# Query projections of pairs 3 to 7 in three float32r passes, with the parts made on ScalarE and VectorE

### What is the reference?

```python
def attention(h, wq, wk, wv, wo):            # h = rmsnorm(layernorm(x)), 256 features
    q = (h @ wq).reshape(b, s, 32, 64)       # 32 query heads
    k = (h @ wk).reshape(b, s, 8, 64)        # 8 key and value heads
    v = (h @ wv).reshape(b, s, 8, 64)
    scores = einsum('bhqd,bhkd->bhqk', q, k) / sqrt(64)
    attn = softmax(where(causal, scores, min))
    return einsum('bhqk,bhkd->bhqd', attn, v) @ wo
h = x + attention(rmsnorm(x, ln1_w), wq, wk, wv, wo)
return h + moe(rmsnorm(h, ln2_w), gate_w, w1, w2, w3)
```

### What was edited?

Pairs 0 to 2 are projected as before. For pairs 3 to 7 the weights of a pair (128x512) and, once, the activations (128x512) are split into a high part, copied by ScalarE into float32r, and a low part, which VectorE makes by a subtraction. The low part of the weights is written over the weights. Each of the 4 products of a projection becomes three matmuls (`product3`). The activations are split before the first copy of keys on ScalarE and after `xn` on VectorE. The weights of pair 3 are split ahead of the loop, those of pair `j + 4` in iteration `j`.

```diff
     def project_q(self, pe, j):
         wait_after(pe, self.q_taken, j)
         wait_after(pe, self.ptb_copied, 2 * (j - 3) + 2)
+        if j >= self.PARTED:
+            pe.wait_ge(self.q_los, j - self.PARTED + 2)
         for i in range(2):
             for k in range(KH):
-                mm = nc.tensor.matmul(self.ps_q[:, i], self.wq(2 * j + i)[:, k * P:(k + 1) * P], self.hn[:, k], start=k == 0, stop=k == KH - 1)
+                if j >= self.PARTED:
+                    f = slice(k * P, (k + 1) * P)
+                    mm = product3(nc, self.ps_q[:, i], self.wq_hi[:, j % 2, i, f], self.wq_lo(j)[:, i, f], self.hn_hi[:, k], self.hn_lo[:, k], k == 0, k == KH - 1)
+                else:
+                    mm = nc.tensor.matmul(self.ps_q[:, i], self.wq(2 * j + i)[:, k * P:(k + 1) * P], self.hn[:, k], start=k == 0, stop=k == KH - 1)
...
+    def part_hn_hi(self, act):
+        self.nc.scalar.activation(self.hn_hi, self.hn[:], ACT.Copy).then_inc(self.q_his, 1)
+
+    def part_hn_lo(self, dve):
+        dve.wait_ge(self.q_his, 1)
+        self.nc.vector.tensor_tensor(self.hn_lo, self.hn[:], self.hn_hi.bitcast(F32), ALU.subtract).then_inc(self.q_los, 1)
+
+    def part_wq_hi(self, act, j):
+        self.loaded_q(act, j)
+        if j - 2 >= self.PARTED:
+            act.wait_ge(self.q_made, j - 1)
+        self.nc.scalar.activation(self.wq_hi[:, j % 2], self.pair_q(j), ACT.Copy).then_inc(self.q_his, 1)
+
+    def part_wq_lo(self, dve, j):
+        self.loaded_q(dve, j)
+        dve.wait_ge(self.q_his, j - self.PARTED + 2)
+        self.nc.vector.tensor_tensor(self.wq_lo(j), self.pair_q(j), self.wq_hi[:, j % 2].bitcast(F32), ALU.subtract).then_inc(self.q_los, 1)
...
# ScalarE
+        act.wait_ge(hn_taken2, 1)
+        act.wait_ge(hn_taken, 1)
+        a.part_hn_hi(act)
         take_k(0)
         take_k(1)
...
         take_values(0)
         a.take_q(act, 2)
+        a.part_wq_hi(act, a.PARTED)
         for j in range(a.NP):
             a.take_pt_a(act, 2 * j)
+            if j + 4 < a.NP:
+                a.part_wq_hi(act, j + 4)
...
# VectorE
+        a.part_hn_lo(dve)
         dve.wait_ge(ld_small, 16)
...
         a.mask_scores(dve, 1)
         a.normalize(dve, 0)
+        a.part_wq_lo(dve, a.PARTED)
         for j in range(a.NP):
             a.take_pt_b(dve, 2 * j)
             a.normalize(dve, 2 * j + 1)
...
             if j + 1 < a.NP:
                 a.mask_scores(dve, 2 * j + 3)
                 a.normalize(dve, 2 * j + 2)
+            if j + 4 < a.NP:
+                a.part_wq_lo(dve, j + 4)
```

More of the change, by code:

```diff
@@ L571, with __init__ @@
     QS, OS = 3, 2
-    def __init__(self, nc, sb, sem, chain, banks, hn, wq, wo, k_t, v_tok, ident, mask, memory):
-        self.chain = chain
+    PARTED = 3
+    def __init__(self, nc, sb, sem, chain, banks, hn, wq, wo, k_t, v_tok, ident, mask, memory, parts, loaded_q, pair_q):
+        self.chain, self.loaded_q, self.pair_q = chain, loaded_q, pair_q
+        self.hn_hi, self.hn_lo, self.wq_hi, self.wq_lo = (parts[s] for s in ("hn_hi", "hn_lo", "wq_hi", "wq_lo"))
         self.nc, self.hn, self.wq, self.wo, self.k_t, self.v_tok, self.ident, self.mask = nc, hn, wq, wo, k_t, v_tok, ident, mask
@@ L586, in __init__ @@
         (self.q_made, self.q_taken, self.s_made, self.nb_made, self.exp_made, self.p_made,
-         self.ta_made, self.tb_made, self.pta_copied, self.ptb_copied, self.o_made, self.o_taken, self.wo_made) = (
+         self.ta_made, self.tb_made, self.pta_copied, self.ptb_copied, self.o_made, self.o_taken, self.wo_made, self.q_his, self.q_los) = (
             sem(s) for s in ("q_made", "q_taken", "s_made", "nb_made", "exp_made", "p_made",
-                             "ta_made", "tb_made", "pta_copied", "ptb_copied", "o_made", "o_taken", "wo_made"))
+                             "ta_made", "tb_made", "pta_copied", "ptb_copied", "o_made", "o_taken", "wo_made", "q_his", "q_los"))
         self.parts = [(h, slice(0, 2 * P), slice(2 * h * P, 2 * (h + 1) * P)) for h in range(2)]
@@ L767, in attention_part, with wq_pair @@
     rooted2 = sem("rooted2")
-    a = Attention(nc, sb, sem, chain, banks, hn_t, wq, wo, k_t, v_tok, ident, k["mask"], k["aside"])
+    def wq_pair(source, j):
+        first = Experts0.FREE * Experts0.WP + lent.index(("wq_tiles", 2 * j // UNITS)) * RW + 2 * j % UNITS * KH * P
+        return source[:, first:first + 2 * KH * P].rearrange("p (u n) -> p u n", u=2)
+    a = Attention(nc, sb, sem, chain, banks, hn_t, wq, wo, k_t, v_tok, ident, k["mask"], k["aside"],
+                  {"hn_hi": k["q_parts"][0], "hn_lo": k["q_parts"][1], "wq_hi": k["q_parts"][2], "wq_lo": lambda j: wq_pair(k["raw_parts"], j)},
+                  lambda eng, j: loaded(eng, "wq_tiles", 2 * j // UNITS), lambda j: wq_pair(k["raw"], j))
     router = Router(nc, sb, sem, chain, "r0", banks[:, 1], t_t, slice(0, T), k["gw0"], k["lower0"], k["w_router"], X0, TOP0, True)
@@ L1027, in vector_program @@
         op.then_inc(xn_made, 1)
+        dve.wait_ge(hn_taken, 1)
+        dve.wait_ge(hn_taken2, 1)
+        a.part_hn_lo(dve)
         dve.wait_ge(ld_small, 16)
@@ L2656, in program @@
         with ExitStack() as part:
+            k["raw_parts"] = tiles_in(part, "at")("raw_parts", [P, (Experts0.DEEP - 1) * Experts0.ROOM], F32R)[:]
+        with ExitStack() as part:
             sb_parts = tiles_in(part, "w1")
@@ L2699, in program @@
             k["spared"], k["parted"] = sem0("spared"), sem0("parted")
+            with ExitStack() as part:
+                sb_parts = tiles_in(part, "at")
+                k["q_parts"] = [sb_parts(s, shape, F32R)[:] for s, shape in (("hn_hi", [P, KH, T]), ("hn_lo", [P, KH, T]), ("wq_hi", [P, 2, 2, KH * P]))]
             gate_s, cx = sb0("gate_s", [P, NE0, T]), sb0("conv_x", [P, NE0, T])
```

### What does the profiler show before the change?

One profiled execution on the slowest core, in us unless ns is written; L12 is line 12 of the kernel. 1 busy time (PEld: TensorE's weight loads), 2 busy tenths in 40 slices (PEclk: granted clock), 3 DMA queues, 4 the chain that ended last, 5 costly groups with the idle time before them and its releaser, 6 DMA issues.

```text
span 237.6 us, 5528 instructions; the slowest of 8 cores (236.3 to 237.6 us)
## 1 busy us (share of the span) xinstructions
PE 227.3 (96%) x2086; PEld 161.5 (68%) x2086; DVE 141.5 (60%) x483; ACT 129.7 (55%) x334; POOL 3.4 (1%) x14
## 2 busy tenths in 40 slices
PE   8899989999999999989999989999989999999994
PEld 7677657787765787657665645666787766569683
DVE  2336786766676358897246228241664899994471
ACT  2438777587667679554331334112649787764240
POOL 1000000000000000000000003000000000000000
PEclk9999999999999999999999999999999999999999
DMA  5999999999430150894199989999799780000000
GB/s 140 264 288 286 303 327 347 317 349 327 178 132 4 38 182 3 162 302 160 43 286 308 343 261 300 340 344 310 268 299 303 257 177 3 0 0 3 4 3 29
DMA packets 13799, 47.45 MB, mean 200 GB/s; under 512 B 1336, under 2 KB 6856, under 8 KB 12744
## 3 DMA queue, kind: packets, MB, share of 16 engines
q1 hardware_dynamic: 13480, 46.45, 63.0%
q10 hardware_dynamic: 288, 0.59, 0.8%
HBM read 46.86 MB, written 0.17 MB: 198 GB/s over the span
## 4 chain that ended last, share of the span: by engine, by line
PE 82%; DVE 9%; ACT 3%; issue 3%; DMA 2%; DVEq 0%; ACTq 0%
PE banks L1274 15%; PE banks L1299 7%; PE banks L612 5%; PE banks L621 5%; PE banks L2249 4%; PE banks L665 3%; PE banks L2214 3%; PE banks L633 3%; PE banks L87 3%; PE banks L643 2%; PE banks L1286 2%; PE banks L2060 2%; DMA k_x_res<-in_x 2%; PE banks L2069 2%; PE banks L848 2%
## 5 line engine op out<-in xcount | busy, mean ns | idle before, releaser
L1274 PE MATMUL banks<-k_raw,l_kv 128*32 128x256 f32 (+1 forms) x640 | 36.8, 381 | 0.0
L679 ACT ACTIVATE k_raw<-k_raw,at_nb 128x256 f32<-128x256 f32 (+1 forms) x64 | 28.2, 444 | 14.2 <-DVE at_nb L702 14.2
L1274 PEld LDWEIGHTS banks<-k_raw,l_kv 128*32 128x32 f32 x640 | 19.6, 110 | 14.5 <-issue 2.5
L1384 DVE TENSOR_TENSOR x_x_g<-l_kv,banks 128x256 f32<-128x256 f32 x20 | 8.3, 419 | 29.3 <-ACT l_kv L1359 29.3
L1359 ACT ACTIVATE l_kv<-banks 128x256 f32<-128x256 f32 x20 | 7.7, 384 | 26.5 <-PE banks L1274 26.4
L702 DVE CUSTOM_DVE_ANT_0 k_raw<-banks,k_small 128x256 f32<-128x256 f32 (+1 forms) x64 | 18.9, 352 | 4.3 <-PE banks L635 4.3
L1299 PE MATMUL banks<-k_raw,x_x_g_t 128*32 128x256 f32 (+1 forms) x320 | 19.1, 379 | 0.0
L718 DVE COPY at_pt_b<-banks 128x256 f32<-128x256 f32 x16 | 6.8, 424 | 17.0 <-PE banks L653 17.0
L712 DVE TENSOR_SCALAR k_raw<-k_raw,at_ri 128x256 f32<-128x256 f32 (+1 forms) x64 | 16.1, 316 | 0.6
L612 PE MATMUL banks<-at_hn_t,k_raw 128*128 128x256 f32 x64 | 15.3, 382 | 0.6 <-DVE at_pt_b L718 0.6
L1299 PEld LDWEIGHTS banks<-k_raw,x_x_g_t 128*32 128x32 f32 x320 | 10.3, 110 | 6.7
(11 more groups left out here) (381 smaller groups left out, 453.4 us busy)
## 6 DMA issues: line engine op xcount, KB each, us to landing
k_raw<-in_x_w SPq DMA_DIRECT2D x32, 768.0 KB, 15.5
k_raw<-in_x_w SPq DMA_DIRECT2D x6, 1088.0 KB, 12.5
k_raw<-in_wq_tiles SPq DMA_DIRECT2D x4, 512.0 KB, 12.6
k_raw<-in_x_w SPq DMA_DIRECT2D x2, 960.0 KB, 13.9
k_raw<-in_wo_tiles SPq DMA_DIRECT2D x3, 512.0 KB, 12.5
k_raw<-in_in_w SPq DMA_DIRECT2D x1, 1344.0 KB, 12.2
k_raw<-in_in_w SPq DMA_DIRECT2D x1, 1160.0 KB, 12.6
k_raw<-in_delta SPq DMA_DIRECT2D x1, 1024.0 KB, 16.1
```

Source lines behind the costliest of these rows:

```text
L679: op = self.nc.scalar.activation(p, p, ACT.Exp, scale=-1.0, bias=self.nb[:, u % 2, n:n + 1], accum_out=self.rs[:, u % 2, n:n + 1])
L1274: mm = self.nc.tensor.matmul(self.ps_uv[u % 2][rows, i * 2 * FS0:(i + 1) * 2 * FS0], self.buf["x"][:, c, first:first + Q1], self.moving(tu ...
```

### How long did it take before?

| | |
|---|---|
| median of 3 runs | 239.43 us (238.99 to 239.70) |
| the profiled execution | 239.1 us, span 237.6 us on its slowest core |
| TensorE busy | 227.3 us (96%) |
| VectorE busy, ScalarE busy | 141.5 us (60%), 129.7 us (55%) |
| all 16 query projections, TensorE (L612) | x64, 15.3 us busy, 382 ns for one record |
| granted TensorE clock | 0.999 to 1.0 on every core |
| the query projections in the span | 11.7 to 59.1 us |

### What did the forecast say?

TensorE, back to back in the attention loop, was taken as the bound, except where VectorE holds a turn; +1.05 us for pair 3's wait less 1.0 us for three shorter projections meant no visible change: 239.5 us, range 238.5 to 240.5.

### What happened to the run time?

Run time went up by 0.64%.

The changed kernel takes 240.82 us (median of 22 runs) against 239.53 us for the kernel before (22 runs): a ratio of 1.0064, 95% interval 1.0049 to 1.0079. The prediction was 239.5 us, 238.5 to 240.5. Comparisons leave out disturbed executions (a die at a lower granted clock, or over 1.5% above the fastest), here one of the 22 of the changed kernel.

The account below looks back on a forecast made before the run.

Parts of the forecast that it names:

- a wait at pair 3: Attention, pair 3: VectorE waits for ScalarE's high part and subtracts, delaying its copy and normalisation; about 1.05 us on the path.
- three shorter projections: Attention iterations 2 to 4: twelve float32r matmuls take 1.40 us instead of 1.73, saving 0.33 us each, 1.0 us together.
- the slow case: Attention: pair 3's wait costs its whole 1.05 us and splitting delays normalisations in iterations 2 to 4; 240.4 us; slower overall 0.24.
- The other parts: Splitting outside pair 3: about 0.58 and 0.67 us of work mostly fall into idle time on ScalarE and VectorE.

### Why was the prediction wrong?

**The main cause lies outside the attention.** The change made the first layer's experts longer (78.66 to 80.20 us in the profiled executions) although it does nothing there: its 42 extra TensorE instructions moved the places, 256 instructions apart, at which TensorE finds its next instructions missing. Three comparisons show it. The kernel before with 42 idle instructions in the same projections and nothing split had experts of 79.76 us, the same stalls in the middle of the same groups of matmuls, and cores 0.84 us longer on the mean (0.21% in time, 0 to 0.41%). The changed kernel with 36 instructions fewer had experts of 79.00 us, and fell from 1.0064 to 1.0022 of the kernel before. And of two changed kernels that leave pair 3 unsplit, the one with the old program length took 239.55 us and the one with 42 instructions more 240.73, with 0.81 us between their mean cores. Beside these 0.8 us the attention's own loss is 0.3 us.

The forecast was a sum, +1.05 us for a wait at pair 3 less 1.0 us for three shorter projections, hence no change. That sum is the failed step: it counted the stretch that the diff touches and put the rest at nothing without a reason. Neither the sum nor the slow case named beside it (240.4 us) had a term for the length of TensorE's program, and that term was the largest.

**What is shown of the mechanism and what is not.** Shown: the stalls have no semaphore, stand 256 instructions apart, move when only the number of instructions is changed, by a few instructions when the program is 6 longer, and come where the 16 DMA engines are busy (share 0.95 to 1.02 in most of 125 to 145 us). Their ends also follow the instruction packets. The traces of the seven kernels, all cores, have 60 such gaps of more than 0.6 us between 105 and 175 us. In every one TensorE went on 0.9 to 1.6 us (median 1.4) after the end of the last 16 KB packet in queue 8, whether the gap was 0.65 or 2.6 us long. On core 1 of the changed kernel the packet ran from 143.14 to 144.08 us; TensorE's last start before it was at 143.06, the next at 145.58. At the other boundaries of that stretch the packet had ended a median 2.9 us before the crossing, and never less than 0.9. So by the timing TensorE waits for the packet. That the packet comes late because of the weight traffic is an inference: a run with less traffic there wasn't tried. The Trainium skill, in "Runtime: NRT & Kernel Launch", section "Instruction fetch mechanics", has each engine refill its instructions in blocks of 16 KiB, 256 instructions; the trace agrees in both numbers. The same section of the Trainium skill calls the cost of a boundary mostly hidden. Here the boundaries named left 0.65 to 2.6 us between two matmul starts, so the measurement decides: hidden at most boundaries, not at these.

**The clock took its part on two cores.** Where the stall left 2.0 and 2.6 us between two matmul starts (cores 0 and 1), the granted clock then fell to 0.50, 1.2 GHz, and these cores ended at 240.9 and 240.5 us while the others ended at 237.8 to 239.2. The time is that of the slowest core, so stalls that differ from core to core cost more than their mean. This part is of the profiled execution and of one other of the 21 compared; the median doesn't rest on it. Nor does such a gap always bring it: in the kernel with 36 instructions fewer one core had a gap of 2.6 us, and its clock stayed at 1.00.

**The wait for pair 3 was right.** Its weights are split ahead of the loop, and VectorE's copy of turned probabilities has to wait for that. Forecast: ScalarE makes the high part from 22.3 to 22.8 us, VectorE subtracts until 23.45, and about 1.05 us fall on the path. Measured: 1.19 us. ScalarE's high part took 0.62 us, where the times of the forecast leave it 0.5; the subtraction began 0.11 us behind it and took 0.69 us, and the copy started behind that. With pair 3 left unsplit the attention fell from 69.69 to 68.50 us, by just that.

**The gain was right in place and nearly in size.** Forecast: 1.40 us for twelve float32r matmuls, 0.33 us less for each of iterations 2 to 4, nothing in 0 and 1. Measured: one start every 0.119 us, 1.43 us for twelve; iterations of 7.57 instead of 7.87 us, 0.30 each; from the turn that waited for pair 3 to the one behind iteration 1's projection 11.66 against 11.65 us. The other parts did fit into idle time, and the normalisations of iterations 2 to 4, which the slow case had late, were in time: no turn behind a projection waited there. The attention's balance was forecast at +0.05 us and measured at +0.29. So 239.5 us missed by 1.3 us, and 0.24 us of that is from the two terms that the sum had.

**What stays open.** The same shift made the experts 0.9 to 1.5 us longer in three kernels, and with the instructions at the start of the kernel before it did so only on half the cores; why a boundary stalls on one core and not on another isn't settled. By medians the changed kernel has 0.4 us more in the experts than the kernel that was only shifted, one execution of each, and the changed kernel's was a long one; a small share of the splitting itself isn't excluded. In time the shift cost 0.2%, 0.4% and 0.5% in the three comparisons, each with an interval of 0.2% or more to either side, so its share of the 0.64% isn't known closely.

### What carries over to other kernels?

When a change alters the number of instructions of an engine that is never idle, compare the two traces in stretches that the change doesn't touch as well, and look for "issue" gaps in the middle of groups of equal instructions. If they move with the program's length, pad or shorten the program to where it was before you judge the change: here 0.42 of 0.64%, by the ratios, was that. And a copy on one engine, followed by a subtraction on the next in program order, belongs where both are idle; placed behind a busy engine it holds up all that stands behind it, here 1.19 us against the 0.91 us that three shorter projections brought.

### What did the runs show of the hardware?

- TensorE stalled without any semaphore at records 2235, 2491 or 2492, and 2747 of its trace, 256 apart to within one, for up to 2.6 us between two matmul starts, in a stretch where the DMA engines were full. Adding 42 instructions that do nothing moved the stalls and made the mean core 0.84 us longer. In all 60 such gaps of the seven kernels TensorE went on 0.9 to 1.6 us after the end of a 16 KB instruction packet.
- On two cores a stall left 2.0 and 2.6 us between two matmul starts, and the granted clock was 0.50 from 148 to 150 us. On a core of another kernel a gap of 2.6 us left it at 1.00.
- With 42 idle instructions at the start, the ten warm-up records behind them took 2.47 us on four cores and 1.35 us on the other four (0.21 and 0.11 us from start to start). The cores with 2.47 us began the key products 1.4 us late, although the granted clock reads 1.00 there on both.
